# Spreading the users of a shared PSUM bank over the slots of a hand-scheduled attention and FFN kernel

## The chip, the cores and the metric

One core of a Trainium2 chip runs the whole program. The metric is the device time of one execution in microseconds; the median of several runs counts.

## The reference, cut to what matters

A block of attention and feed-forward over 16 batches of 512 tokens of width 128, 16 heads of width 8, in float32:

```python
x = embedded                                   # (16, 512, 128)
xn = layernorm(x)
q, k, v = xn @ Wq.T + bq, xn @ Wk.T + bk, xn @ Wv.T + bv     # per head: (512, 8)
p = softmax(q @ k.T / sqrt(512)) * triu(ones)  # mask after the softmax
a = layernorm(xn + p @ v) * gamma + beta
x = x + layernorm(a)                           # called y in the kernel
h = gelu(ternary_linear(layernorm(x), w_up))   # 512 wide, exact gelu; divides by the rms of its input
x = x + layernorm(ternary_linear(h, w_down))
```

## The kernel before

Every engine runs its own list of instructions, and all lists are written out by one clock of slots. Batch b has the slots 32 b to 32 b + 31 for its scores. `due(n, offset)` names the batch for which slot n is `offset` slots behind that batch's start, so `if due(n, -70) is not None: q_project(...)` puts the projection of q 70 slots ahead of the batch's first score. The pieces of some four batches interleave, so that every 32 slots the same pattern comes again. Below, "slot 6" means all slots that are 6 modulo 32. Inside one slot an engine works in the order of the `slot(n)` function of its block. Between engines only semaphores hold the order; a piece that is early waits at the head of its engine's list, and all that stands behind it waits too.

In each slot TensorE makes two fills of PSUM for two heads each, with bfloat16 operands: a maximum fill (`max_unit`, L354: queries on the partitions, 24 slots ahead of the scores), whose row maxima VectorE takes (L696), and a score fill (`score_unit`, L340: keys on the partitions, minus the maximum by two more rows of the operands), whose exp ScalarE takes (L603). GpSimd cuts the diagonal block of the exp (`mask`, L890), and four slots later TensorE sums values and denominators into the bank `sums` in two halves of a step (`sum_step`, L380 to L391). The fills share a ring of three buffers (`FILLS`, `ring_of`, `wait_ring`): each fill waits until the reader of the third fill before it is done. The two up fills of the feed-forward (L364, slots `U0`, `U1`; read by the GELU, L587) go through the same ring. In the order of the ring the score fill of slot n waits for the row maximum of slot n-1, and the maximum fill of slot n for the exp of slot n-2.

One further bank, `misc`, serves everything else in turn: the transposes of xn and xr (L397), the projections q, k and v (L414, L419, L425), the two transposes of the shift, i.e. of the negated row maxima (L403), the four pieces of the down projection (L441) and the sums of squares of h (L452). `take_misc` makes each user wait for the reader of the one before.

Around that, per batch: VectorE clamps xnT, adds the bias of v, splits the row maxima into two bfloat16 parts (`split_shift`, L739 and L741), transposes the sums, inverts the denominators (`invert`, L752) and takes all statistics. ScalarE normalises (L517), copies q and k out (L548 to L562), copies values, shifts, xrT and the down result, squares h (L593). GpSimd splits q and k into three bfloat16 parts in steps mid, left and low (L896, L901, L906) and makes the reciprocal roots, of which `rs_c` (L955 to L982) is what ScalarE's normalisation of xr waits for. SyncE's queue stores the parts to DRAM (`parts_out`, L232), and `rows_in` (L240) loads them back as q_rows and k_rows once the scores of two batches before are over; the next `parts_out` waits until these loads have landed.

Of the kernel before, what the change touches and what calls it, by code (L numbers as in the profile page):

```python
# [13 lines left out]
P = 128  # L14
# [26 lines left out]
U0, U1 = 71, 72  # L41
# [47 lines left out]
def build(nc, x, wq, bq, wk, bk, wv, bv, gamma, beta, w_up, w_down, out):  # L89
    with ExitStack() as ctx:  # L90
# [3 lines left out]
        def sem(name):  # L94
# [60 lines left out]
        hT = sb("hT", [P, FT, S])  # L155
        h2 = sb("h2", [P, FT, S])
# [12 lines left out]
            v_placed v_copied mid_done mid_left low_done parts_stored rows_loaded""".split()  # L169
# [5 lines left out]
            h2_done ssq_ready ssq_copied msq_done rmsh_done rmsh_eps sqh_done  # L175
# [25 lines left out]
        def _(sp):  # L201
# [70 lines left out]
            def slot(n):  # L272
                if due(n, -104) is not None:
                    x_load(due(n, -104))
                    if due(n, -104) == 0:
                        rest_of_setup()
                if due(n, -74) is not None:
                    xn_store(due(n, -74))
                if due(n, -60) is not None:
                    parts_out(due(n, -60), 0, Q_PART)  # L280
                if due(n, -56) is not None:
                    parts_out(due(n, -56), 1, K_PART)
                if due(n, -32) is not None:
# [19 lines left out]
        def _(pe):  # L303
# [142 lines left out]
            def square_sums(b):  # L446
                take_misc(sm["ssq_copied"], b + 1)
                wait(pe, sm["h2_done"], FT * (b + 1))
                blocks = h2[:, :, :].rearrange("p f (t g r) -> p f g t r", t=T, g=4)
                for f in range(FT):  # L450
                    for g in range(4):
                        last = nc.tensor.matmul(misc[32 * g:32 * g + 32, 0:P], ones[:, 0:32], blocks[:, f, g],  # L452
                                                start=f == 0, stop=f == FT - 1)
                last.then_inc(sm["ssq_ready"], 1)

            def slot(n):
                if max_at(n):
                    max_unit(*max_at(n))
                if due(n, U1) is not None:
                    up_fill(due(n, U1), 1)  # L460
                late = step_at(n) and step_at(n)[1] % (STEPS // 2) == 0 and step_at(n)[2] == 0
                if step_at(n) and not late:
                    sum_step(*step_at(n))
                if due(n, -74) is not None:
                    xn_transpose(due(n, -74))
                if due(n, -70) is not None:
                    q_project(due(n, -70))
                if due(n, -68) is not None:
                    k_project(due(n, -68))
                if due(n, -66) is not None:  # L470
                    v_project(due(n, -66))
# [4 lines left out]
                if due(n, 69) is not None:  # L476
                    xr_transpose(due(n, 69))
                for t, at in enumerate((75, 76, 78, 79)):
                    if due(n, at) is not None:
                        down(due(n, at), t)  # L480
                if due(n, 80) is not None:
                    square_sums(due(n, 80))
                if score_at(n):
                    score_unit(*score_at(n))
                if late:
                    sum_step(*step_at(n))
# [10 lines left out]
        def _(act):  # L497
# [47 lines left out]
            def q_high(b):  # L545
                wait(act, sm["q_ready"], b + 1)
                wait(act, sm["parts_stored"], 12 * DMA * b)
                nc.scalar.activation(parts[:, 0, 0, :], misc[:, :], ACT.Identity, bias=bias[:, 0:1], scale=1.0)  # L548

            def q_whole(b):  # L550
                wait(act, sm["low_done"], 2 * b - 1)
                nc.scalar.activation(qk[:, 0, :], misc[:, :], ACT.Identity, bias=bias[:, 0:1], scale=1.0  # L552
                                     ).then_inc(sm["q_copied"], 1)

            def k_high(b):
                wait(act, sm["k_ready"], b + 1)
                wait(act, sm["parts_stored"], 12 * DMA * b)
                nc.scalar.activation(parts[:, 0, 1, :], misc[:, :], ACT.Identity, bias=bias[:, 1:2], scale=1.0)

            def k_whole(b):  # L560
                wait(act, sm["low_done"], 2 * b)
                nc.scalar.activation(qk[:, 1, :], misc[:, :], ACT.Identity, bias=bias[:, 1:2], scale=1.0  # L562
                                     ).then_inc(sm["k_copied"], 1)
# [18 lines left out]
            def gelu(b):  # L582
                wait(act, sm["t_ready"], b)
                wait(act, sm["h2_done"], FT * b)
                for n in range(2):
                    wait(act, sm["up_ready"], 2 * b + n + 1)
                    nc.scalar.activation(hT[:, 2 * n:2 * n + 2, :], ring_of("up", b, n)[:, :, :], ACT.Gelu  # L587
                                         ).then_inc(sm["gelu_done"], 1)
# [17 lines left out]
            def slot(n):  # L606
# [7 lines left out]
                if due(n, -70) is not None:  # L614
                    q_high(due(n, -70))
                if due(n, -69) is not None:
                    q_whole(due(n, -69))
                if due(n, -68) is not None:
                    k_high(due(n, -68))
                if due(n, -67) is not None:  # L620
                    k_whole(due(n, -67))
# [19 lines left out]
                for f, at in enumerate((73, 74, 75, 78)):  # L641
                    if due(n, at) is not None:
                        square(due(n, at), f)
                if due(n, 79) is not None:
                    t_copy(due(n, 79))
# [8 lines left out]
        def _(dve):  # L654
# [81 lines left out]
            def split_shift(b, g):  # L736
                wait(dve, sm["max_done"], UNITS * b + UNITS // 2 * (g + 1))
                wait(dve, sm["shift_ready"], 2 * b + g - 1)
                nc.vector.tensor_copy(shift[g][:, 0], neg_max[:, 8 * g:8 * g + 8, :]).then_inc(sm["shift_hi"], 1)  # L739
                wait(dve, sm["shift_hi"], 2 * b + g + 1)  # L740
                nc.vector.tensor_tensor(shift[g][:, 1], neg_max[:, 8 * g:8 * g + 8, :], shift[g][:, 0],  # L741
                                        ALU.subtract).then_inc(sm["shift_lo"], 1)
                wait(dve, sm["shift_lo"], 2 * b + g + 1)
# [38 lines left out]
            def slot(n):  # L782
# [13 lines left out]
                if due(n, -8) is not None:  # L796
                    split_shift(due(n, -8), 0)
# [20 lines left out]
                for half, at in enumerate((48, 50)):  # L818
# [11 lines left out]
                if due(n, 81) is not None:  # L830
                    square_sums(due(n, 81))
# [19 lines left out]
        def _(pool):  # L851
# [42 lines left out]
            def split_mid(b, n):  # L894
                wait(pool, sm[("q_copied", "k_copied")[n]], b + 1)
# [87 lines left out]

            def d_root(b):
# [25 lines left out]
            def slot(n):  # L1010
# [8 lines left out]
                if due(n, -67) is not None:  # L1019
# [41 lines left out]
                if due(n, 82) is not None:  # L1061
                    d_root(due(n, 82))
                if due(n, 83) is not None:
                    d_square(due(n, 83))
                if due(n, 91) is not None:
                    d_scale(due(n, 91))
                if n == SETUP:
# [25 lines left out]
```

## Time and profile before

| | us |
|---|---|
| median of 3 runs (1124.18 to 1134.43) | 1129.62 |
| the profiled execution | 1124.26 |
| its span | 1122.5 |
| busy in the span: TensorE, weight loads beside it | 905.8, 349.0 |
| VectorE, ScalarE, GpSimd | 826.7, 776.5, 616.5 |

The span is the stretch from the first to the last recorded instruction. Busy times of engines overlap; busy time of weight loads overlaps TensorE's. A matmul's end is modelled, and successive matmuls overlap, so that the distance of their starts says more than their lengths.

### The profile page before, as it was taken

The numbers are of one execution on the slowest core, as the hardware profiler recorded it, in microseconds if no ns is written. First come the engines' busy times: TensorE is split into PE (matmuls) and PEld (weight loads), VectorE is DVE, ScalarE is ACT, GpSimd is POOL, SyncE is SP. The second block draws the span as 40 slices with busy tenths as digits, with TensorE's granted clock in tenths as the row PEclk, the third lists the DMA queues.
The fourth block names the chain that finished last, engine by engine and source line by source line (L and its number), as shares of the span: only waits on it lengthen the run. The fifth ranks groups of instructions, "written<-read, shape, count | busy, mean of one in ns | idle before, by whom it ended". The sixth has DMA issues, their size and how long they took to land.

```text
span 1122.5 us, 24412 instructions
## 1 busy us (share of the span) xinstructions
PE 905.8 (81%) x9197; PEld 349.0 (31%) x9197; DVE 826.7 (74%) x1489; ACT 776.5 (69%) x1059; POOL 616.5 (55%) x1185
## 2 busy tenths in 40 slices
PE   3357888888989888888889888888988888898844
PEld 1112222332323232332324233332323233333322
DVE  2498897787786878788786878878787878786221
ACT  2115767877777777777777777776877777777842
POOL 6414364665665555656564555656565565454642
PEclk9998999999999999999999999999999999999976
DMA  3525151506142241605142151605134060401000
GB/s 109 84 77 123 31 124 31 124 22 134 29 78 68 59 105 30 133 22 111 37 87 75 44 120 31 133 21 100 45 73 92 21 134 12 78 3 30 21 1 19
DMA packets 100645, 74.91 MB, mean 67 GB/s; under 512 B 8488, under 2 KB 100392, under 8 KB 100520
## 3 DMA queue, kind: packets, MB, share of 16 engines
q1 hardware_dynamic: 100528, 73.36, 30.2%
q8 instruction: 72, 1.18, 0.5%
q14 instruction: 45, 0.37, 0.1%
HBM read 39.19 MB, written 34.08 MB: 65 GB/s over the span
## 4 chain that ended last, share of the span: by engine, by line
PE 43%; ACT 19%; DVE 17%; issue 14%; DMA 3%; POOL 3%; SPq 1%; ACTq 0%; POOLq 0%; DVEq 0%
DVE neg_max L696 11%; ACT probs L603 8%; PE ring L340 8%; PE sums L380 6%; PE misc L441 6%; PE ring L364 6%; PE ring L354 4%; PE sums L391 3%; PE sums L385 2%; DMA k_rows<-part_dram 2%; ACT xr L517 2%; PE misc L397 2%; ACT a_out L517 2%; PE misc L414 2%; PE misc L425 2%
## 5 line engine op out<-in xcount | busy, mean ns | idle before, releaser
L696 DVE TENSOR_REDUCE neg_max<-ring 128x2 f32<-128x1024 f32 x512 | 614.7, 1215 | 180.0 <-PE ring L354 178.4
L603 ACT ACTIVATE probs<-ring 128x1024 f32<-128x1024 f32 x512 | 519.2, 1023 | 220.4 <-PE ring L340 215.7
L890 POOL TENSOR_SCALAR_AFFINE_SELECT diag<-probs 128x256 f32<-128x256 f32 x512 | 209.8, 410 | 384.6 <-ACT probs L603 383.9
L354 PE MATMUL ring<-k_rows,q_rows 48*128 48x512 bf16 x1024 | 201.2, 391 | 33.8 <-ACT probs L603 21.4
L340 PE MATMUL ring<-q_rows,k_rows 50*128 50x512 bf16 x1024 | 200.3, 388 | 26.6 <-DVE neg_max L696 24.4
L380 PE MATMUL sums<-probs,v_one 128*32 128x512 f32 (+3 forms) x2048 | 191.8, 446 | 8.6 <-issue 4.1
L391 PE MATMUL sums<-probs,v_one 128*32 128x128 f32 (+2 forms) x1536 | 119.6, 383 | 0.0
L340 PEld LDWEIGHTS ring<-q_rows,k_rows 50*128 50x128 bf16 x1024 | 49.1, 93 | 194.4 <-issue 91.2
L385 PE MATMUL sums<-diag,v_only 128*32 128x128 f32 x2048 | 107.7, 282 | 1.4 <-POOL diag L890 1.4
L354 PEld LDWEIGHTS ring<-k_rows,q_rows 48*128 48x128 bf16 x1024 | 49.8, 94 | 119.5 <-ACT probs L603 64.3
L441 PE MATMUL misc<-downT,hT 128*128 128x128 f32 x512 | 72.5, 286 | 4.2 <-ACT hT L587 3.0
L441 PEld LDWEIGHTS misc<-downT,hT 128*128 128x128 f32 x512 | 61.5, 191 | 37.9 <-issue 36.0
L364 PE MATMUL ring<-xrT,upT 128*128 128x512 f32 x128 | 66.5, 648 | 8.1 <-ACT xrT L580 8.1
L380 PEld LDWEIGHTS sums<-probs,v_one 128*32 128x32 f32 x2048 | 40.8, 108 | 94.8 <-issue 84.0
L385 PEld LDWEIGHTS sums<-diag,v_only 128*32 128x32 f32 x2048 | 45.7, 108 | 67.2 <-issue 60.6
L896 POOL TENSOR_TENSOR parts<-qk,parts 128x512 bf16<-128x512 f32 x32 | 37.1, 1159 | 27.8 <-ACT qk L552 27.8
L391 PEld LDWEIGHTS sums<-probs,v_one 128*32 128x32 f32 x1536 | 40.8, 109 | 21.8 <-issue 21.8
L593 ACT ACTIVATE h<-hT 128x512 f32<-128x512 f32 x64 | 39.6, 627 | 0.0
L702 DVE BATCH_NORM_STATS2 stat_b<-a_out 128x6 f32<-128x128 f32 x64 | 15.1, 277 | 32.0 <-POOL a_out L940 32.0
L517 ACT ACTIVATE xn<-x_in,rs 128x128 f32<-128x128 f32 x64 | 27.6, 488 | 15.7 <-POOL rs L884 15.7
L901 POOL TENSOR_TENSOR qk<-qk,parts 128x512 f32<-128x512 f32 x32 | 37.2, 1164 | 0.3
L906 POOL TENSOR_TENSOR parts<-qk,parts 128x512 bf16<-128x512 f32 x32 | 37.0, 1158 | 0.3
(116 smaller groups left out, 1001.2 us busy)
## 6 DMA issues: line engine op xcount, KB each, us to landing
part_dram<-parts SPq DMA_DIRECT2D x192, 128.0 KB, 2.4
q_rows<-part_dram SPq DMA_DIRECT2D x32, 384.0 KB, 6.0
k_rows<-part_dram SPq DMA_DIRECT2D x32, 384.0 KB, 9.7
x_in<-in_L_attn_embedded_dram SPq DMA_DIRECT2D x16, 256.0 KB, 3.1
xn_dram<-xn SPq DMA_DIRECT2D x16, 256.0 KB, 2.4
xn_res<-xn_dram SPq DMA_DIRECT2D x16, 256.0 KB, 3.1
x_res<-in_L_attn_embedded_dram SPq DMA_DIRECT2D x16, 256.0 KB, 2.8
out_dram<-o_sb SPq DMA_DIRECT2D x16, 256.0 KB, 9.4
```

The source lines that it names most:

```text
L340: last = nc.tensor.matmul(ring_of("score", b, s)[:, hp, :], k_rows[b % 2][r:r + ROWS_M, pair, kt * P:(kt + 1) * P], q_rows[b % 2][r:r + RO ...
L354: last = nc.tensor.matmul(ring_of("max", b, u)[:, hp, :], q_rows[b % 2][r:r + ROWS, pair, qt * P:(qt + 1) * P], k_rows[b % 2][r:r + ROWS, ...
L364: last = nc.tensor.matmul(ring_of("up", b, n)[:, f % 2, :], upT[:, f * P:(f + 1) * P], xrT[:, :], start=True, stop=True)
L380: nc.tensor.matmul(sums[32 * j:32 * j + 32, kt * P:], v_one[b % 2][:, kt, i, 8, :], probs[n + j // 2][:, j % 2, kt * P:], start=first, sto ...
L385: last = nc.tensor.matmul(sums[32 * j:32 * j + 32, kt * P:(kt + 1) * P], v_only[b % 2][:, kt, i, 4 * g + j, :], diag[n + j // 2][:, j % 2, :],
L391: last = nc.tensor.matmul(sums[32 * j:32 * j + 32, 0:kt * P], v_one[b % 2][:, kt, i, 4 * g + j, :], probs[n + j // 2][:, j % 2, 0:kt * P], ...
L441: last = nc.tensor.matmul(misc_t[:, t, :], hT[:, f, t * P:(t + 1) * P], downT[:, f, :], start=f == 0, stop=f == FT - 1)
L517: last = nc.scalar.activation(dst[:, t, :], src[:, t, :], ACT.Identity, bias=r[:, 3, t:t + 1], scale=r[:, 1, t:t + 1])
L593: nc.scalar.activation(h2[:, f, :], hT[:, f, :], ACT.Square).then_inc(sm["h2_done"], 1)
L603: nc.scalar.activation(probs[s % RING][:, :, :], ring_of("score", b, s)[:, :, :], ACT.Exp, scale=INV_SQRT_S).then_inc(sm["exp_done"], 1)
L696: nc.vector.tensor_reduce(neg_max[:, 2 * (u // T):2 * (u // T) + 2, u % T], ring_of("max", b, u)[:, :, :], AX_X, ALU.max, negate=True).the ...
L890: nc.gpsimd.affine_select(out=diag[s % RING][:, :, :], in_=probs[s % RING][:, :, kt * P:(kt + 1) * P], compare_op=ALU.is_ge, fill=0.0, bas ...
```

## The change

It moves pieces to other slots, on five engines, and gives four of them another form.

- TensorE: the transposes of xn from 74 slots ahead of the batch to 73, q, k, v from 70, 68, 66 to 69, 67, 65, xr from slot 69 to 70, two of the down pieces from 76 and 79 to 77 and 80, the sums of squares from 80 to 82, the two up fills from 71 and 72 to 72 and 73. The two halves of the first sums step of eight are done together in the second half's slot.
- ScalarE: q and k are first copied out whole in float32 (`whole`), which frees the bank, and rounded to bfloat16 from that copy one slot later (`high`); before, both were read from the bank, the rounding first. Two of the four squares of h stay, two go to GpSimd. A GELU of one column is put ahead of the wait for the up fill; the table load goes with it.
- VectorE: the first split of the shift one slot earlier; its rounding is a maximum of the operand with itself, two inputs, instead of a copy; the maximum of the denominators with a constant has the tensor as a second input too.
- GpSimd: the six split steps from 67, 62, 61, 60, 59, 57 slots ahead to 66, 64, 62, 61, 60, 59, and the two squares, in slots 76 and 77.
- SyncE: the parts are stored 61 and 58 slots ahead instead of 60 and 56.

```diff
-U0, U1 = 71, 72
+U0, U1 = 72, 73
...
-                if due(n, -60) is not None:
-                    parts_out(due(n, -60), 0, Q_PART)
-                if due(n, -56) is not None:
-                    parts_out(due(n, -56), 1, K_PART)
+                if due(n, -61) is not None:
+                    parts_out(due(n, -61), 0, Q_PART)
+                if due(n, -58) is not None:
+                    parts_out(due(n, -58), 1, K_PART)
...
-                late = step_at(n) and step_at(n)[1] % (STEPS // 2) == 0 and step_at(n)[2] == 0
-                if step_at(n) and not late:
-                    sum_step(*step_at(n))
+                if step_at(n):
+                    b, w, half = step_at(n)
+                    if w % (STEPS // 2):
+                        sum_step(b, w, half)
+                    elif half == 1:
+                        sum_step(b, w, 0)
+                        sum_step(b, w, 1)
...
-                for t, at in enumerate((75, 76, 78, 79)):
+                for t, at in enumerate((75, 77, 78, 80)):
...
-                if due(n, 80) is not None:
-                    square_sums(due(n, 80))
+                if due(n, 82) is not None:
+                    square_sums(due(n, 82))
...
+            def whole(b, n):
+                wait(act, sm[("q_ready", "k_ready")[n]], b + 1)
+                wait(act, sm["low_done"], 2 * b - 1 + n)
+                nc.scalar.activation(qk[:, n, :], misc[:, :], ACT.Identity, bias=bias[:, n:n + 1], scale=1.0
+                                     ).then_inc(sm[("q_copied", "k_copied")[n]], 1)
+
+            def high(b, n):
+                wait(act, sm[("q_copied", "k_copied")[n]], b + 1)
                 wait(act, sm["parts_stored"], 12 * DMA * b)
...
+                nc.scalar.copy(parts[:, 0, n, :], qk[:, n, :]).then_inc(sm["high_done"], 1)
...
                 wait(act, sm["t_ready"], b)
-                wait(act, sm["h2_done"], FT * b)
+                wait(act, sm["h2p_done"], 2 * b)
+                nc.scalar.activation(warm[:, :], ones[:, 0:1], ACT.Gelu)
                 for n in range(2):
...
-                for f, at in enumerate((73, 74, 75, 78)):
+                for f, at in ((0, 74), (2, 75)):
                     if due(n, at) is not None:
                         square(due(n, at), f)
...
-                nc.vector.tensor_copy(shift[g][:, 0], neg_max[:, 8 * g:8 * g + 8, :]).then_inc(sm["shift_hi"], 1)
+                nc.vector.tensor_tensor(shift[g][:, 0], neg_max[:, 8 * g:8 * g + 8, :], neg_max[:, 8 * g:8 * g + 8, :],
+                                        ALU.max).then_inc(sm["shift_hi"], 1)
...
-                nc.vector.tensor_scalar(inv_den[:, :, :], sums_t[g][:, :, :, HD], DEN_MIN, None, ALU.max
-                                        ).then_inc(sm["den_done"], 1)
+                nc.vector.scalar_tensor_tensor(inv_den[:, :, :], sums_t[g][:, :, :, HD], DEN_MIN,
+                                               sums_t[g][:, :, :, HD], ALU.max, ALU.max).then_inc(sm["den_done"], 1)
...
+            def square(b, f):
+                wait(pool, sm["gelu_done"], 2 * b + f // 2 + 1)
+                wait(pool, sm["ssq_ready"], b)
+                nc.gpsimd.tensor_tensor(h2[:, f, :], hT[:, f, :], hT[:, f, :], ALU.mult).then_inc(sm["h2p_done"], 1)
...
-                if due(n, -67) is not None:
-                    split_mid(due(n, -67), 0)
+                if due(n, -66) is not None:
+                    split_mid(due(n, -66), 0)
+                if due(n, -64) is not None:
+                    split_left(due(n, -64), 0)
                 if due(n, -62) is not None:
-                    split_left(due(n, -62), 0)
+                    split_low(due(n, -62), 0)
                 if due(n, -61) is not None:
-                    split_low(due(n, -61), 0)
+                    split_mid(due(n, -61), 1)
                 if due(n, -60) is not None:
-                    split_mid(due(n, -60), 1)
+                    split_left(due(n, -60), 1)
                 if due(n, -59) is not None:
-                    split_left(due(n, -59), 1)
-                if due(n, -57) is not None:
-                    split_low(due(n, -57), 1)
+                    split_low(due(n, -59), 1)
```

## Rows read from the trace of the kernel before

**Rows 1.** Stretch of one period: its length, busy (count) of PE, PEld, DVE, ACT, POOL.

```profile
528.23:592.05 63.82, 55.05 (x574) 21.23 (x575) 51.10 (x93) 48.44 (x67) 37.61 (x74) 1.00 0.33 72
```

**Rows 2.** What PE waited for in that period: us in total, times, longest.

```profile
PE ring L354 <- ACT probs L603: 1.5, 3, 1.1
PE ring L340 <- DVE neg_max L696: 1.2, 3, 0.6
PE misc L397 <- ACT xn L517: 1.0, 1, 1.0
PE misc L425 <- ACT qk L562: 0.9, 1, 0.9
PE misc L452 <- ACT t_sb L598: 0.8, 1, 0.8
PE misc L397 <- ACT xr L517: 0.7, 1, 0.7
PE misc L419 <- ACT qk L552: 0.7, 1, 0.7
PE misc L414 <- ACT shiftT L575: 0.6, 1, 0.6
PE ring L364 <- ACT xrT L580: 0.5, 1, 0.5
```

**Rows 3.** The page's group of the exp: busy us, mean ns, idle before it.

```profile
L603 ACT ACTIVATE probs<-ring 128x1024 f32<-128x1024 f32 x512 | 519.2, 1023 | 220.4 <-PE ring L340 215.7
```

**Rows 4.** Timeline of the DMA queue (start us, us, line, what).

```profile
196.50 0.85 SPq L240 DMA_DIRECT2D q_rows<-part_dram  x2
...
515.03 0.86 SPq L240 DMA_DIRECT2D q_rows<-part_dram  x2
...
527.18 7.74 SPq L232 DMA_DIRECT2D part_dram<-parts  x12
...
897.94 0.84 SPq L240 DMA_DIRECT2D q_rows<-part_dram  x2
```

**Rows 5.** Timeline of ACT in the period of rows 1.

```profile
530.32 1.28 ACT L587 ACT_TABLE_LOAD   x1 [1.21 <-PE ring L364]
531.61 1.94 ACT L587 ACTIVATE hT<-ring 128x1024 f32<-128x1024 f32 x2
...
554.57 0.70 ACT L569 COPY v_one<-v_only 128x256 f32<-128x256 f32 x2
...
585.49 0.87 ACT L517 ACTIVATE xr<-y,rs_c 128x128 f32<-128x128 f32 x2
```

**Rows 6.** Timeline of PE in that period.

```profile
530.15 0.39 PE L354 MATMUL ring<-k_rows,q_rows 48*128 48x512 bf16 x2
530.47 1.98 PE L364 MATMUL ring<-xrT,upT 128*128 128x512 f32 x4
...
553.93 0.85 PE L391 MATMUL sums<-probs,v_one 128*32 128x384 f32 x8
...
554.95 0.38 PE L354 MATMUL ring<-k_rows,q_rows 48*128 48x512 bf16 x2
```

**Rows 7.** Timeline of POOL in that period.

```profile
528.15 1.16 POOL L906 TENSOR_TENSOR parts<-qk,parts 128x512 bf16<-128x512 f32 x1
...
578.79 0.41 POOL L890 TENSOR_SCALAR_AFFINE_SELECT diag<-probs 128x256 f32<-128x256 f32 x1 [1.96 <-ACT probs L603]
...
584.64 0.20 POOL L982 TENSOR_TENSOR rs_c<-rs_c 128x4 f32<-128x4 f32 x1
```

**Rows 8.** Timeline of DVE in that period.

```profile
528.16 1.19 DVE L739 CAST shift<-neg_max 128x32 bf16<-128x32 f32 x1
529.38 0.33 DVE L741 TENSOR_TENSOR shift<-neg_max,shift 128x32 bf16<-128x32 f32 x1
...
530.58 1.23 DVE L696 TENSOR_REDUCE neg_max<-ring 128x2 f32<-128x1024 f32 x1 [0.35 <-PE ring L354]
...
564.59 0.19 DVE L741 TENSOR_TENSOR shift<-neg_max,shift 128x32 bf16<-128x32 f32 x1
```

More of the change, by code:

```diff
@@ L155, in build @@
         hT = sb("hT", [P, FT, S])
+        warm = sb("warm", [P, 1])
         h2 = sb("h2", [P, FT, S])
@@ L168, in build @@
             xn_stored xnT_ready xnT_copied q_ready q_copied k_ready k_copied v_ready v_added
-            v_placed v_copied mid_done mid_left low_done parts_stored rows_loaded""".split()
+            v_placed v_copied high_done mid_done mid_left low_done parts_stored rows_loaded""".split()
         names += """scoresT_ready exp_done masked summed scores_ready max_done
@@ L174, in build @@
             statc mvc epsc powc mulc addc invc rsc xr_done xrT_ready xrT_copied up_ready gelu_done
-            h2_done ssq_ready ssq_copied msq_done rmsh_done rmsh_eps sqh_done
+            h2_done h2p_done ssq_ready ssq_copied msq_done rmsh_done rmsh_eps sqh_done
             t_ready t_copied statd mvd vard_done rsd o_done stored""".split()
@@ L447, in square_sums @@
                 take_misc(sm["ssq_copied"], b + 1)
-                wait(pe, sm["h2_done"], FT * (b + 1))
+                wait(pe, sm["h2_done"], 2 * (b + 1))
+                wait(pe, sm["h2p_done"], 2 * (b + 1))
                 blocks = h2[:, :, :].rearrange("p f (t g r) -> p f g t r", t=T, g=4)
@@ L460, in slot @@
                     up_fill(due(n, U1), 1)
-                late = step_at(n) and step_at(n)[1] % (STEPS // 2) == 0 and step_at(n)[2] == 0
-                if step_at(n) and not late:
-                    sum_step(*step_at(n))
[L464 to L471, printed above, removed]
+                if step_at(n):
[5 more added lines that the diff above has]
+                        sum_step(b, w, 1)
+                if due(n, -73) is not None:
+                    xn_transpose(due(n, -73))
+                if due(n, -69) is not None:
+                    q_project(due(n, -69))
+                if due(n, -67) is not None:
+                    k_project(due(n, -67))
+                if due(n, -65) is not None:
+                    v_project(due(n, -65))
                 if due(n, -7) is not None:
@@ L475, in slot @@
                     shift_transpose(due(n, 9), 1)
-                if due(n, 69) is not None:
-                    xr_transpose(due(n, 69))
-                for t, at in enumerate((75, 76, 78, 79)):
+                if due(n, 70) is not None:
+                    xr_transpose(due(n, 70))
+                for t, at in enumerate((75, 77, 78, 80)):
                     if due(n, at) is not None:
                         down(due(n, at), t)
-                if due(n, 80) is not None:
-                    square_sums(due(n, 80))
+                if due(n, 82) is not None:
+                    square_sums(due(n, 82))
                 if score_at(n):
                     score_unit(*score_at(n))
-                if late:
-                    sum_step(*step_at(n))
                 if due(n, U0) is not None:
@@ L543, in norm_c @@
                 normalise(xr, y[b % 2], rs["c"], half, "xr_done")
-            def q_high(b):
-                wait(act, sm["q_ready"], b + 1)
-                wait(act, sm["parts_stored"], 12 * DMA * b)
[L548 to L563, printed above, removed]
+            def whole(b, n):
[5 more added lines that the diff above has]
+                wait(act, sm[("q_copied", "k_copied")[n]], b + 1)
+                wait(act, sm["parts_stored"], 12 * DMA * b)
+                nc.scalar.copy(parts[:, 0, n, :], qk[:, n, :]).then_inc(sm["high_done"], 1)
             def copy_values(b):
@@ L613, in slot @@
                         norm_x(due(n, at), half)
[L614 to L619, printed above, removed]
-                if due(n, -67) is not None:
-                    k_whole(due(n, -67))
+                for which, at in enumerate((-69, -67)):
+                    if due(n, at) is not None:
+                        whole(due(n, at), which)
+                for which, at in enumerate((-68, -66)):
+                    if due(n, at) is not None:
+                        high(due(n, at), which)
                 if due(n, -67) == 0:
@@ L640, in slot @@
                     xr_copy(due(n, 70))
-                for f, at in enumerate((73, 74, 75, 78)):
+                for f, at in ((0, 74), (2, 75)):
                     if due(n, at) is not None:
                         square(due(n, at), f)
-                if due(n, 79) is not None:
-                    t_copy(due(n, 79))
+                if due(n, 80) is not None:
+                    t_copy(due(n, 80))
                 if n == SETUP:
@@ L795, in slot @@
                     v_add(due(n, -65))
-                if due(n, -8) is not None:
-                    split_shift(due(n, -8), 0)
+                if due(n, -9) is not None:
+                    split_shift(due(n, -9), 0)
                 if due(n, 7) is not None:
@@ L817, in slot @@
                     aggregate("a", due(n, 41))
-                for half, at in enumerate((48, 50)):
+                for half, at in enumerate((49, 50)):
                     if due(n, at) is not None:
@@ L829, in slot @@
                     aggregate("c", due(n, 61))
-                if due(n, 81) is not None:
-                    square_sums(due(n, 81))
+                if due(n, 82) is not None:
+                    square_sums(due(n, 82))
                 for half, at in enumerate((86, 89)):
@@ L894, in split_mid @@
             def split_mid(b, n):
-                wait(pool, sm[("q_copied", "k_copied")[n]], b + 1)
+                wait(pool, sm["high_done"], 2 * b + n + 1)
                 nc.gpsimd.tensor_tensor(parts[:, 1, n, :], qk[:, n, :], parts[:, 0, n, :], ALU.subtract
@@ L1018, in slot @@
                     bias_of("1", due(n, -79))
-                if due(n, -67) is not None:
-                    split_mid(due(n, -67), 0)
+                if due(n, -66) is not None:
+                    split_mid(due(n, -66), 0)
+                if due(n, -64) is not None:
+                    split_left(due(n, -64), 0)
                 if due(n, -62) is not None:
-                    split_left(due(n, -62), 0)
+                    split_low(due(n, -62), 0)
                 if due(n, -61) is not None:
-                    split_low(due(n, -61), 0)
+                    split_mid(due(n, -61), 1)
                 if due(n, -60) is not None:
-                    split_mid(due(n, -60), 1)
+                    split_left(due(n, -60), 1)
                 if due(n, -59) is not None:
-                    split_left(due(n, -59), 1)
-                if due(n, -57) is not None:
-                    split_low(due(n, -57), 1)
+                    split_low(due(n, -59), 1)
                 if due(n, -23) is not None:
@@ L1060, in slot @@
                     c_bias(due(n, 66))
-                if due(n, 82) is not None:
-                    d_root(due(n, 82))
                 if due(n, 83) is not None:
-                    d_square(due(n, 83))
+                    d_root(due(n, 83))
+                if due(n, 84) is not None:
+                    d_square(due(n, 84))
                 if due(n, 91) is not None:
                     d_scale(due(n, 91))
+                for f, at in ((1, 76), (3, 77)):
+                    if due(n, at) is not None:
+                        square(due(n, at), f)
                 if n == SETUP:
```

## The prediction

> **What bounds the kernel now.** I read the busy shares by stretch first. In one period of a batch, 63.82 us, TensorE is busy 55.05, VectorE 51.10, ScalarE 48.44 and GpSimd 37.61 [rows 1]. TensorE is the fullest, yet it stands still for 63.82 - 55.05 = 8.77 us: what is lost is lost in handing over. So the second view is what TensorE waited for in that period [rows 2]. Nine rows make 7.9 us, three waits of 0.4 and less the rest. They are of three kinds. First the shared bank misc: xn 1.0 and xr 0.7 (ScalarE still normalises what TensorE is to transpose), q 0.7 and k 0.9 (ScalarE still copies them out), t_sb 0.8, shiftT 0.6, and xrT 0.5 (a copy that must be over before the next fill). Together 5.2 us; each is a piece in the slot right behind its releaser. Then exp, 1.5 us, one wait of it 1.1. Then row maxima, 1.2.
>
> Two rules of the three ring buffers matter below: the score fill of slot n needs the row maximum of slot n-1, the maximum fill of slot n the exp of slot n-2. With a row maximum of 1.2 us [rows 8] and an exp of 1.0 [rows 3], TensorE can run only about a slot ahead of either.
>
> The third view is the DMA queue: the loads of q_rows of batches 3 and 14 are issued at 196.50 and 897.94 [rows 4], so 11 whole periods take 701.4 us, 63.8 each. What a period gains counts eleven times; the rest of the span has only parts of it.
>
> **The change part by part.**
>
> *Misc users spread out.* The transposes of xn and xr, q, k, v, two down pieces and the square sums each get a slot more behind their releaser. A slot is 63.82/32 = 2.0 us, longer than any of these waits, so xn, xr, q, k, t_sb, shiftT and a short one for the split shift go: 1.0 + 0.7 + 0.7 + 0.9 + 0.8 + 0.6 + 0.4 = 5.1 us. Copying q and k out whole and rounding them from SBUF afterwards keeps ScalarE's number of operations, and only frees the bank earlier; the rounding's wait for the stored parts was over long before. The first sums step of each half, a slot later, frees the other short waits, 0.5.
>
> *The 0.5 for xrT* goes by half. The first up fill now stands behind slot 8's score, and the ring lets it start when exp 7 is over, which on ScalarE stands behind the xrT copy. I keep 0.25 (between 0 and the 0.5 of now).
>
> *GELU table early: nothing in the steady state.* The load starts at 530.32 after 1.21 us of waiting for the first up fill [rows 5], and so looks like 1.28 us on the path. But the second GELU needs the second up fill, which runs from 530.47 for 1.98, to 532.45 [rows 6]. The two GELUs run from 531.61 for 1.94 [rows 5]: the second starts near 532.6, a tenth after its data. An early load makes the first GELU early and leaves the second, the exp table load behind it and the next exp where they are. So 1.0 of the 1.1 us wait for exp stays. In the drained end, where no exp follows, the load's 1.3 us are gained once.
>
> *Two squares to GpSimd.* ScalarE loses two operations, GpSimd gains two of some 1.16 us, by its two-input step of the same 128x512 [rows 7]. In slots 12 and 13 GpSimd has only masks beside them, and a mask is wanted two slots behind its exp; that slack hides them. Without it each would hold a sums step by up to 1.2. I take 0.
>
> *VectorE's casts and denominators.* The cast takes 1.19 us in this group of heads, starting 0.01 after a GpSimd step of 1.16 [rows 7, 8] and ending with it: it waits for GpSimd. The nearest row for the new form is the subtraction behind it, 0.33 here and 0.19 in the other group [rows 8]. So a cast gives back between 0 (it waits just the same) and 1.0, the denominators' maximum the same. They fall into slots 7 and 4, where by my count TensorE waits for ScalarE and not for VectorE, so I credit 0 and charge 0.
>
> The Trainium skill (SBUF — State Buffer, section "SBUF: two separate sides") says that a GpSimd operation which reads SBUF and a VectorE operation with two SBUF inputs lock each other out for a whole instruction. That speaks against this part, as the new forms have two such inputs. The trace leans its way: the two-input subtraction took 0.33 where GpSimd's mask had followed its step, 0.19 elsewhere. By the rule the casts go on waiting; the second rival prices that from rows.
>
> **What comes late next.** I went through the 32 slots of the new order with the two ring rules, operations as long as recorded, and 0.4 us from a fill's start to its reader's (530.15 to 530.58 [rows 6, 8]). New idle time of TensorE:
> - Slots 18 to 21. The square sums now hold up score 18, and ScalarE copies the values (0.70 [rows 5]) right behind that exp. From score 18 on ScalarE needs 0.4 + 1.0 + 0.6 + 0.9 = 2.9 us until exp 19 ends. TensorE needs 2.1 until it wants slot 21: a score 0.2, then slot 19 with a maximum fill of 0.3 (530.15 to 530.47) and sums and score of 1.0 (553.93 to 554.95 [rows 6]), then slot 20's 0.5 without sums. That leaves 0.8, of which 0.1 passes under the last matmul: 0.7.
> - Slots 23 to 27. Clamping xnT and splitting the first shift now share VectorE's slot 23, and ScalarE normalises in 23 and 24. Between 0 (VectorE has nothing more in slot 24) and 1.2 (it stays a row maximum late): 0.55.
> - Slot 6. GpSimd's chain for rs_c ends at 584.64 + 0.20, 0.65 us ahead of its use at 585.49 [rows 5, 7]. Now two more split steps stand ahead of it (mid and low of q; left was there): 2 x 1.16 = 2.3. An idle 1.96 before a mask there [rows 7] may take them up. So ScalarE waits between 0 (2.3 is under 1.96 + 0.65) and 1.7 (2.3 - 0.65). The slots before are to get shorter, which eats the idle time: I take 1.0. Behind that wait stands exp 4, and for it maximum fill 6, which has some 0.25 to spare: 0.75.
> - Slot 4, behind the transpose of the sums: 0.3 of the 1.2 us for row maxima, between 0 and 0.6.
> - Slot 8. q_rows and k_rows of the next batch are issued at 515.03, when score 31 is done, and have landed at 527.18, when the queue goes on to the parts behind them [rows 4]. The first maximum fill that reads them starts at 530.15, 3.0 us later [rows 6]. Now the first up fill (1.98) stands behind that fill instead of ahead of it, and waits of 1.0 to 1.7 between score 31 and it go (xr, row maxima), 0.75 coming: some 0.2 to spare. A longer transfer in some periods makes TensorE wait; I take 0.2 on average, between 0 and 1.
>
> Idle after: 1.0 + 0.25 + 0.7 + 0.55 + 0.75 + 0.3 + 0.2 = 3.75, against 8.77. That is **5.0 us less per period**, 58.8.
>
> **Sum.** 11 x 5.0 = 55. In the two periods before batch 3 only the projections' part counts (1.0 + 0.7 + 0.9 + 0.6 + 0.4 less 0.55, some 3 each): 6. In the two behind, without projections, t_sb, xr and the first sums steps, 2.3 each with a little for row maxima: 4.6. The half period after them 1, the end 1.3. Together 68. The profiled execution took 1124.26 (span 1122.5), so 1056. The runs shown have a median of 1129.62, 5.4 above it; I add half of that for the new median: **1059**.
>
> **Rivals.**
> - *GpSimd and the loads cost more* (0.18). The rs_c wait is 1.7, the loads cost 1.0, masks come 0.5 late: 0.7 + 0.8 + 0.5 = 2 of the 5.0 are lost, 11 x 3 + 13 = 46, with the 3 for the median 1081. For it: GpSimd's slots 30 to 5 become nearly full. Against: its idle 1.96 there.
> - *The new VectorE forms wait like the old* (0.3, a part of the forecast's case). A microsecond in slots 4 and 7, where VectorE then reaches TensorE by 0.3: 11 x 0.3, 1062. This is the rule cited above.
> - *Nearly all waits go* (0.12): only GELU's and half of xrT's stay. 7 a period: 1124 - 77 - 13 + 3 = 1037.
> - *No change* (0.06): what TensorE no longer waits for in misc it waits for in row maxima. VectorE at 51 of 64 us speaks against it.
> - *Slower* (0.04): GpSimd's chain up to rs_c. If VectorE holds up the split steps in it, as one of them now holds up the cast, norm_c waits, with exp 4 behind it and TensorE behind that. From 6 us of wait it takes more than the 5.0 that the spread gives; at 7.5 a period loses 1.5 net: 1124 + 16 + 3 = 1143. Against: the chain's steps show 1.16, no sign of being held.
>
> **How the numbers follow.** The forecast, 1045 to 1075, has 0.60; the others stand above. The range takes in most of the first rival and part of the third: 1040 to 1092. A measurement of this kernel tells about 1%, 11 us, from no change. Faster by more has 0.60 + 0.18 + 0.12 = 0.90, within it 0.06, slower 0.04.
>
> **What would show it.** In the changed kernel's profile: a period near 58.8 us; no waits in misc for q, k, t_sb, xn and shiftT; one of about 1 us of a maximum fill for exp behind the GELUs still there; the GELU table loaded early and the second GELU still released by the second up fill; xr waiting for rs_c by about 1 us; the first maximum fill of a batch starting within half a microsecond of the landing of k_rows. Wrong would be no wait for rs_c, a period set by row maxima, sums that wait for masks, or an early load that shortens the wait for exp.

## The result and the profile after

The changed kernel takes 1063.56 us in the median of 4 runs (1061.16 to 1065.88), against 1128.94 of the kernel before, a ratio of 0.942 with a 95% interval of 0.937 to 0.947. Forecast were 1059 and a range of 1040 to 1092. The profiled execution took 1064.95 with a span of 1063.2.

One whole period, between the issues of two loads of q_rows, with the columns of [rows 1]:

```profile
489.08:548.39 59.31, 54.26 (x576) 21.46 (x574) 51.61 (x93) 47.38 (x66) 39.87 (x76) 1.00 0.37 78
```

It is 4.5 us shorter than the 63.82 of [rows 1], forecast 5.0. TensorE stands still for 59.31 - 54.26 = 5.05 us instead of 8.77. What it waits for there (answering to [rows 2]: us in total, times, longest):

```profile
PE ring L341 <- DVE neg_max L690: 2.9, 4, 1.4
PE ring L355 <- ACT probs L599: 1.8, 2, 1.1
PE ring L355 <- DVE sums_t L742: 0.2, 1, 0.2
```

No row of misc is left; the six of [rows 2] are gone, and so is the up fill's wait for xrT. The exp kept its wait of 1.1. But row maxima, forecast at 0.3 apart from the first shift's slots, now take 2.9. The timeline of TensorE around slots 2 to 7 shows three of these four:

```profile
493.91 0.39 PE L341 MATMUL ring<-q_rows,k_rows 50*128 50x512 bf16 x2 [1.42 <-DVE neg_max L690]
...
496.17 0.39 PE L341 MATMUL ring<-q_rows,k_rows 50*128 50x512 bf16 x2 [0.33 <-DVE neg_max L690]
...
502.12 0.39 PE L341 MATMUL ring<-q_rows,k_rows 50*128 50x512 bf16 x2 [0.75 <-DVE neg_max L690]
502.35 0.38 PE L355 MATMUL ring<-k_rows,q_rows 48*128 48x512 bf16 x2
```

What VectorE does there, in its own timeline of the next period: a pair of last sums (`final`, which adds up the result o_sb) took 1.54 us, z (the head outputs, divided by their denominators) 1.44.

```profile
546.19 1.51 DVE L772 SCALAR_TENSOR_TENSOR o_sb<-t_sb,rs_d,y 128x128 f32<-128x128 f32 x2
...
550.48 1.54 DVE L772 SCALAR_TENSOR_TENSOR o_sb<-t_sb,rs_d,y 128x128 f32<-128x128 f32 x2
551.95 3.47 DVE L690 TENSOR_REDUCE neg_max<-ring 128x2 f32<-128x1024 f32 x3
...
558.79 1.44 DVE L755 TENSOR_TENSOR z<-sums_t,inv_den 128x256 f32<-128x256 f32 x1
...
562.54 0.19 DVE L733 TENSOR_TENSOR shift<-neg_max 128x32 bf16<-128x32 f32 x1
```

And GpSimd beside it:

```profile
546.29 1.25 POOL L891 TENSOR_TENSOR parts<-qk,parts 128x512 bf16<-128x512 f32 x1
...
550.69 1.19 POOL L896 TENSOR_TENSOR qk<-qk,parts 128x512 f32<-128x512 f32 x1
...
558.80 1.16 POOL L901 TENSOR_TENSOR parts<-qk,parts 128x512 bf16<-128x512 f32 x1
```

Each of the three long VectorE entries has a split step starting within about 0.2 us of it, and ends 0.1 to 0.3 us after that step. In the kernel before no split step stood beside the last sums, and the one in z's slot (524.32 to 525.47) was all but over when z started at 525.41, for 0.41 us. The groups by line say it for the whole run, the first fence before, the second after (busy us, mean ns):

```profile
L777 DVE SCALAR_TENSOR_TENSOR o_sb<-t_sb,rs_d,y 128x128 f32<-128x128 f32 x64 | 23.0, 403 | 3.2 <-POOL rs_d L1007 3.2
L760 DVE TENSOR_TENSOR z<-sums_t,inv_den 128x256 f32<-128x256 f32 x32 | 13.8, 430 | 0.0
```

```profile
L772 DVE SCALAR_TENSOR_TENSOR o_sb<-t_sb,rs_d,y 128x128 f32<-128x128 f32 x64 | 39.9, 667 | 3.2 <-POOL rs_d L1007 3.2
L755 DVE TENSOR_TENSOR z<-sums_t,inv_den 128x256 f32<-128x256 f32 x32 | 24.6, 770 | 0.0
```

So the casts stopped colliding with GpSimd, and the last sums and z began to.

There is a second difference. Most periods of the changed kernel last 59.3 us, two last 61.3. In these two TensorE's granted clock averages 0.94. Stretches of 2 us within the first of them (columns as in rows 1, the number behind POOL is the clock):

```profile
370.00:372.00 2.00, 0.75 (x8) 0.32 (x12) 2.00 (x3) 0.42 (x2) 1.92 (x5) 0.96 1.13 168
372.00:374.00 2.00, 2.00 (x12) 0.28 (x6) 2.00 (x3) 0.83 (x2) 2.00 (x5) 0.50 1.15 174
374.00:376.00 2.00, 1.73 (x10) 0.30 (x10) 1.77 (x3) 2.00 (x4) 2.00 (x3) 0.50 1.13 167
376.00:378.00 2.00, 2.00 (x18) 0.53 (x12) 1.97 (x4) 1.34 (x3) 1.86 (x3) 0.50 0.90 166
378.00:380.00 2.00, 2.00 (x16) 0.57 (x12) 1.61 (x3) 1.02 (x1) 0.64 (x3) 0.83 0.26 70
```

From about 372 to 378 the clock is at 0.50, the lower of its two levels, 1.2 of 2.4 GHz. Ahead of it stands the 1.42 us wait of slot 2. The two periods together cost 4 us.

### The profile page after: what moved, and what is told of

The parts are those of the page before. It is cut to its first block, busy times and chain, and to the rows that moved or that the text cites. A ratio compares the mean times of both kernels' runs of the same rounds, so it can differ in the third digit from the quotient of the medians.

```text
span 1063.2 us, 24458 instructions
## 1 busy us (share of the span) xinstructions
PE 903.9 (85%) x9197; PEld 353.6 (33%) x9197; DVE 832.7 (78%) x1489; ACT 760.1 (71%) x1043; POOL 650.9 (61%) x1217
## 3 DMA queue, kind: packets, MB, share of 16 engines
q8 instruction: 72, 1.18, 0.5%
## 4 chain that ended last, share of the span: by engine, by line
PE 45%; DVE 25%; issue 10%; ACT 9%; POOL 5%; DMA 4%; SPq 2%; POOLq 0%; ACTq 0%; DVEq 0%
DVE neg_max L690 16%; PE sums L381 9%; PE ring L341 7%; PE ring L355 6%; PE ring L365 6%; PE misc L442 6%; ACT probs L599 5%; PE sums L392 3%; DVE o_sb L772 3%; DMA k_rows<-part_dram 3%; PE sums L386 3%; ACT a_out L521 1%; PE misc L420 1%; PE misc L415 1%; DVE z L755 1%
## 5 line engine op out<-in xcount | busy, mean ns | idle before, releaser
L355 PE MATMUL ring<-k_rows,q_rows 48*128 48x512 bf16 x1024 | 203.4, 395 | 45.8 <-ACT probs L599 28.8
L381 PE MATMUL sums<-probs,v_one 128*32 128x512 f32 (+3 forms) x2048 | 194.4, 452 | 1.0 <-ACT probs L599 0.7
L386 PEld LDWEIGHTS sums<-diag,v_only 128*32 128x32 f32 x2048 | 49.4, 109 | 83.7 <-issue 54.5
L891 POOL TENSOR_TENSOR parts<-qk,parts 128x512 bf16<-128x512 f32 x32 | 38.1, 1191 | 27.9 <-ACT parts L558 27.9
L583 ACT ACTIVATE hT<-ring 128x1024 f32<-128x1024 f32 x32 | 32.4, 1016 | 18.9 <-PE ring L365 18.9
L772 DVE SCALAR_TENSOR_TENSOR o_sb<-t_sb,rs_d,y 128x128 f32<-128x128 f32 x64 | 39.9, 667 | 3.2 <-POOL rs_d L1007 3.2
L982 POOL TENSOR_TENSOR h<-hT 128x512 f32<-128x512 f32 x32 | 33.3, 1040 | 14.6 <-ACT hT L583 14.6
```

What stands on the lines that cost most here:

```text
L355: last = nc.tensor.matmul(ring_of("max", b, u)[:, hp, :], q_rows[b % 2][r:r + ROWS, pair, qt * P:(qt + 1) * P], k_rows[b % 2][r:r + ROWS, ...
L381: nc.tensor.matmul(sums[32 * j:32 * j + 32, kt * P:], v_one[b % 2][:, kt, i, 8, :], probs[n + j // 2][:, j % 2, kt * P:], start=first, sto ...
L386: last = nc.tensor.matmul(sums[32 * j:32 * j + 32, kt * P:(kt + 1) * P], v_only[b % 2][:, kt, i, 4 * g + j, :], diag[n + j // 2][:, j % 2, :],
L772: last = nc.vector.scalar_tensor_tensor(o_sb[:, t, :], t_sb[:, t, :], rs_d[:, 4, t:t + 1], y[b % 2][:, t, :], ALU.mult, ALU.add)
```

## The experiments

Times are medians; ratios are to the kernel before, run on the same chip.

**1. Without the early table load.**

```diff
-                nc.scalar.activation(warm[:, :], ones[:, 0:1], ACT.Gelu)
```

> The changed kernel without the GELU of one column, so that the table load comes after the wait for the first up fill again. Theory of the prediction (the second GELU waits for the second up fill, so an early load is hidden): within 0.3 us per period of the changed kernel, 1061 to 1067 us, and the maximum fill behind the GELUs waits 1.0 to 1.2 us for exp as it does now. Rival (the load lies on the path): 1.28 us more per period in 15 periods, about 1080 us.

1064.35 us, ratio 0.944 (0.941 to 0.947): no difference from the changed kernel. Why can be read from ScalarE's timeline of the changed kernel. The load and the column are over at 506.2, the first GELU runs at once, and the second waits 0.81 us for the second up fill:

```profile
504.73 1.28 ACT L580 ACT_TABLE_LOAD   x1
506.02 0.20 ACT L580 ACTIVATE warm<-ones 128x1 f32<-128x1 f32 x1
506.13 1.01 ACT L583 ACTIVATE hT<-ring 128x1024 f32<-128x1024 f32 x1
507.95 1.02 ACT L583 ACTIVATE hT<-ring 128x1024 f32<-128x1024 f32 x1 [0.81 <-PE ring L365]
```

**2. VectorE's former forms in the changed kernel.** Cast and one-tensor maximum come back (the two `-` forms of the diff).

> The changed kernel with VectorE's former cast and former maximum of the denominators. Theory A (what counts is which GpSimd step stands beside them, and in the new slots none of 1.16 us does): cast and denominators stay at 0.2 to 0.4 us, the time at 1061 to 1068 us. Rival (the forms themselves wait for GpSimd wherever it is busy): 0.8 to 1.0 us more for one or both per period on VectorE, in a stretch where TensorE waits for it, 1073 to 1085 us.

1062.43, ratio 0.943 (0.939 to 0.947). The cast's mean is 0.18 us, the denominators' 0.27. In its new slot the old cast collides with nothing either. The denominators are held only a little in one group of heads (0.30 us against 0.17 in the other), and for 1.10 and 1.14 us in two periods at the lower clock, where the new form takes 1.13 and 1.19: theory A.

**3. Last sums and z apart from the split steps.**

```diff
-                for half, at in enumerate((94, 96)):
+                for half, at in enumerate((93, 97)):
...
-                if due(n, 37) is not None:
-                    scale_z(due(n, 37), 1)
+                if due(n, 38) is not None:
+                    scale_z(due(n, 38), 1)
```

> The changed kernel with three VectorE steps moved out of the slots of GpSimd's split steps: the halves of the last sum from slots 94 and 96 to 93 and 97, z of the second half from 37 to 38. Same work. Theory (the moved split steps lock out the two-input steps of VectorE, and that is why TensorE waits 1.42 and 0.75 us for row maxima in slots 2 and 7): each o_sb pair falls from 1.5 to about 0.7 us, z from 1.44 to 0.41, both waits go and leave at most 0.7 us for the chain of rs_c: 1.5 to 2.2 us less per period, 1038 to 1049 us. Rival (VectorE is full in these slots whatever stands beside it): the waits move, 1060 to 1068 us.

1048.89, ratio 0.930 (0.928 to 0.932), 1.4% under the changed kernel. The last sums fall to a mean of 0.444 us, z to 0.539; not wholly to their least, as the second pair still meets the end of a step, and the denominators, which were not moved, now take 0.83 instead of 0.33 in one group. What TensorE waits for in a period of 58.31 us:

```profile
PE ring L355 <- ACT probs L599: 2.2, 3, 1.1
PE ring L341 <- DVE neg_max L690: 0.9, 2, 0.5
PE ring L355 <- DMA k_rows<-part_dram: 0.4, 1, 0.4
```

Row maxima have gone from 2.9 to 0.9, and two waits that the prediction had named have come out from behind them: the loads of k_rows, and in ScalarE's timeline the chain of rs_c:

```profile
427.56 0.88 ACT L521 ACTIVATE xr<-y,rs_c 128x128 f32<-128x128 f32 x2 [0.59 <-POOL rs_c L977]
```

All whole periods of the profiled execution have a clock of 1.00. Most last 58.21 us, 1.1 less than in the changed kernel and not the 1.5 to 2.2 expected; of the 14.9 us that the eleven periods gained together, 4 are those at the lower clock. So the time came out as expected, but the gain per period was overestimated.

**4. Only the spread.** The changed kernel without the early load, with the former VectorE forms and all four squares on ScalarE (slots 74, 75, 76, 79).

> Only the spread of the slots (misc users, up fills, split steps, q and k copied out whole first): old VectorE forms, no early table load, all four squares on ScalarE. Theory of the prediction (the spread gives the whole gain, the three other parts nothing): 1061 to 1072 us. Rival (the other parts carry a part of the gain, about 1 us per period each): 1085 us or more.

1063.76, ratio 0.944 (0.941 to 0.947). A period at full clock lasts 59.31 us, as in the changed kernel. The spread of the slots is the whole gain; the three other parts are worth nothing measurable together.

**5. GpSimd's split steps in their former slots**, the rest as changed.

```diff
-                if due(n, -66) is not None:
-                    split_mid(due(n, -66), 0)
-                if due(n, -64) is not None:
-                    split_left(due(n, -64), 0)
+                if due(n, -67) is not None:
+                    split_mid(due(n, -67), 0)
                 if due(n, -62) is not None:
-                    split_low(due(n, -62), 0)
+                    split_left(due(n, -62), 0)
...
```

(q's low part and k's three go back to 61, 60, 59 and 57 ahead in the same way.)

> The changed kernel with GpSimd's six split steps back in their former slots (67, 62, 61, 60, 59, 57 ahead), so that none stands in slots 30 and 0 beside the last sums. Theory (the moved split steps lock VectorE out): o_sb pairs fall from 1.5 to 0.7 us, the wait of 1.42 us in slot 2 goes, and with it the stretches at the lower clock; z, denominators or shift in slots 4 to 7 are still held by up to 1.2 us: 1042 to 1056 us. Rival (VectorE is full in slots 30 to 3 whatever stands beside it): 1060 to 1068 us.

1047.80, ratio 0.931 (0.927 to 0.935). The last sums take 0.351 us in the mean. z still meets a split step, in slot 5, and is held:

```profile
429.49 1.45 DVE L755 TENSOR_TENSOR z<-sums_t,inv_den 128x256 f32<-128x256 f32 x1
433.25 0.42 DVE L733 TENSOR_TENSOR shift<-neg_max 128x32 bf16<-128x32 f32 x1
```

This time nothing of VectorE moved, only GpSimd, and the wait in slot 2 is gone all the same. In a period of 57.77 us the row maxima that TensorE waits for are down from 2.9 us to

```profile
PE ring L341 <- DVE neg_max L690: 0.8, 2, 0.4
```

one of 0.41 in slot 7, behind the held z, and one of 0.43 in slot 25. All whole periods have a clock of 1.00. So the new slots of the split steps, a part of the change, cost some 16 us: a quarter of what the change gained.

**6. The same with VectorE's former forms.**

> The same, and VectorE's former cast and former maximum of the denominators, which now stand beside split steps again. If two-input forms are locked out as the one-tensor forms are: the same lengths and the same time as with the new forms within 6 us. If the new forms run beside GpSimd: cast and denominators at 0.2 to 0.35 us there and 1.2 us here, 1 to 2 us more per period on VectorE, 6 to 20 us longer than with the new forms.

1046.07, ratio 0.930 (0.925 to 0.934): no difference from experiment 5. The cast there:

```profile
435.41 0.40 DVE L733 CAST shift<-neg_max 128x32 bf16<-128x32 f32 x1
```

It takes 0.40 us against 0.42 for the two-input form in the same slot; where no split step stands beside them they take 0.18 and 0.19. Only one of each is held longer, 1.18 and 1.20 us, ahead of the whole periods. So both forms of the cast wait alike, and what decides is what stands beside them. With 0.2 us at stake the equal time alone would not tell the forms apart, and the denominators, expected beside split steps here, meet none in either run (means of 0.19 and 0.23); for them the lengths in experiment 2 say the same.

**7. k and v right behind their releaser.**

```diff
-                if due(n, -67) is not None:
-                    k_project(due(n, -67))
-                if due(n, -65) is not None:
-                    v_project(due(n, -65))
+                if due(n, -68) is not None:
+                    k_project(due(n, -68))
+                if due(n, -66) is not None:
+                    v_project(due(n, -66))
```

> The changed kernel with the projections of k and v one slot earlier on TensorE, right behind the slot in which ScalarE copies q and k out; nothing else moves. Theory (each wait for misc stands by itself and comes back with its place): waits of 0.6 to 0.8 and 0.8 to 1.0 us for qk in every period, 1.2 to 1.7 us more per period in 14 or so, 1078 to 1090 us. Rival (what is lost there is slack that a later wait would have taken): under 0.5 us per period, 1060 to 1070 us.

1088.09, ratio 0.965 (0.962 to 0.969), 2.3% over the changed kernel. The two waits are back:

```profile
PE misc L426 <- ACT qk L552: 0.8, 1, 0.8
PE misc L420 <- ACT qk L552: 0.5, 1, 0.5
```

The period is 61.22 us, 1.9 more than 59.31 at full clock and above the 1.2 to 1.7 expected. The two rows make 1.3 of it; TensorE is busy 0.4 longer (54.67), and its waits for exp are 0.3 longer. Two pieces one slot off are worth nearly 40% of the change's gain.

**8. A first combination**: experiment 3, with the copy of values from 14 slots ahead to 13, q's low split behind the bias of rs_c within its slot, and the first statistics of the down result in slot 88.

> A version to beat both: last sums and z apart from the split steps as before, ScalarE's copy of the values one slot later (away from the square sums), the low split of q behind the bias of rs_c in the same slot, and the first statistics of the down result from slot 86 to 88. Theory: the wait of 0.7 us for exp in slot 21 goes, the one of 0.45 in slot 6 turns into a wait for the loads of k_rows, the one of 0.43 in slot 25 shrinks: 0.7 to 1.2 us less per period than with the steps apart alone, 1030 to 1041 us. Rival (these waits are passed on to the next slot): 1045 to 1050 us.

1045.68, ratio 0.927 (0.924 to 0.931). That is 3 us under experiment 3, not clear of it, and above what was expected. The wait in slot 21 fell only from 0.71 to 0.51, so the copy had made only 0.2 of it; that the square sums ahead of score 18 make the rest, as the prediction had it, is not shown, as no run moves them alone. The other two waits did what was expected: the one in slot 6 turned into one of 0.25 for the loads of k_rows, the one in slot 25 fell to 0.23. A period lasts 57.88 us, 0.3 less than in experiment 3 and not 0.7 to 1.2. The expectation was wrong in that size.

**9. k's split steps moved behind z and the shift**, q's back in their former slots; the copy of values and the statistics as in 8; k's parts stored accordingly later.

```diff
...
+                if due(n, -56) is not None:
+                    split_left(due(n, -56), 1)
+                if due(n, -54) is not None:
+                    split_low(due(n, -54), 1)
```

> A version to beat the others: the changed kernel with q's split steps in their former slots, k's left and low steps moved on to slots 8 and 10 (56 and 54 ahead), behind VectorE's z and shift, k's parts stored 53 ahead, the copy of the values one slot later and the first statistics of the down result in slot 88. Theory (two-input steps of VectorE are free when no split step stands beside them): z at 0.41, the wait of 0.41 us in slot 7 and 0.2 us of the exp wait in slot 21 go, a short wait for the loads of k_rows may come: a period of 57.0 to 57.5 us, 1036 to 1043 us. Rival (that stretch is bound by the loads of k_rows): the gain there is given back at the first maximum fill, 1044 to 1048 us.

1038.76 (1036.97 to 1040.87), ratio 0.922 (0.920 to 0.923), the best of all: 2.3% under the changed kernel. z and the last sums run at their least:

```profile
L772 DVE SCALAR_TENSOR_TENSOR o_sb<-t_sb,rs_d,y 128x128 f32<-128x128 f32 x64 | 19.6, 351 | 3.2 <-POOL rs_d L1007 3.2
L755 DVE TENSOR_TENSOR z<-sums_t,inv_den 128x256 f32<-128x256 f32 x32 | 13.2, 411 | 0.0
```

In a stretch of 57.5 us, about a period, TensorE waits 2.0 us for exp, 0.5 for the loads of k_rows and 0.2 for row maxima. The eleven whole periods last 57.7 us in the mean, a little more than expected: in some of them the loads cost 1 us, so that a part of what the rival named came about.

**10. The same without the three other parts.**

> The same without the three other parts of the change: old VectorE forms, no early table load, four squares on ScalarE. Theory (these three parts are worth nothing once the slots are spread): within 5 us of the version with them. Rival (with fewer waits left they begin to count): 6 us or more longer.

1040.35, ratio 0.923 (0.921 to 0.924), the same within the spread of the runs.

## Why the prediction came out as it did

*The spread.* Right, mechanism and most of the size: all waits in misc went, experiment 4 shows that nothing else carried the gain, and experiment 7 that the waits of k and v come back with the place.

*The first up fill* was forecast to wait 0.25 for exp 7. It doesn't.

*The early table load.* Right: the second GELU waits for the second up fill in the changed kernel, the 1.1 us wait for exp stays, and experiment 1 takes the load back for no loss.

*Squares on GpSimd, and VectorE's forms*, credited with nothing, gave nothing (experiments 2, 4, 6, 10). The two-input form of the cast waits for GpSimd as the cast does: 0.42 and 0.40 us beside a split step in experiments 5 and 6, at most 1.20 and 1.18. That two-input forms wait for a GpSimd step is the rule of the Trainium skill (SBUF — State Buffer, section "SBUF: two separate sides") that spoke against them; these lengths, and z's 1.44, agree with it. The reason for the nothing was in part wrong, though: TensorE was to wait for ScalarE and not for VectorE in slots 4 and 7, and it does wait for row maxima there, 0.33 and 0.75.

*What comes late next.* Slots 18 to 21 had 0.7 us forecast and show 0.71. Slots 23 to 27 had 0.55 and show 0.43. Slot 4 had 0.3 and shows 0.33 with 0.18 behind it. **The step that failed is the one for slots 2 and 6 to 7.** The prediction put a wait for rs_c there, worth 0.75 us of TensorE, and 0.2 for the loads of k_rows. In the changed kernel rs_c is ready at 496.20 and xr starts at 496.59 without waiting; k_rows have landed at 500.84 and are first read at 502.35. In their place VectorE is late, 1.42 and 0.75 us. "No wait for rs_c" and "a period set by row maxima" were the prediction's own signs of being wrong: the first came about, and row maxima are the largest wait. Two terms had been put at nothing without a reason. The collision with GpSimd was weighed only for the operations whose form changed, not for the two-input operations that stay as they are and get a moved split step beside them. And TensorE had waited for a row maximum in slot 2 before the change too, while the prediction kept of the 1.2 us only the 0.3 of slot 4:

```profile
519.00 0.39 PE L340 MATMUL ring<-q_rows,k_rows 50*128 50x512 bf16 x2 [0.64 <-DVE neg_max L696]
```

Experiments 3 and 5 show the collision from both sides: moving VectorE's steps away, or GpSimd's, takes the 1.42 away. Of the 0.75 in slot 7, 0.41 stay in experiment 5, where z is still held, and nothing in experiment 9, where it is not.

Experiment 3 also shows that waits for rs_c and for the loads were near, and hidden behind the one that was missed: ScalarE waits 0.59 us for rs_c there, TensorE 0.35 for the loads in the period shown, though not in most. What rs_c costs TensorE stays open. In experiment 3 it waits 0.45 us for exp in slot 6, but it does so in experiment 5 too, where ScalarE never waits for rs_c in a whole period.

*The sum.* Idle time was to be 3.75 us. It is 5.05, of which the list names 4.9: the forecast lost 2.2 (slots 2 and 7) and had 1.2 too much (0.75 + 0.25 + 0.2). TensorE's busy time fell by 0.8 too, which was not counted; why is not shown (in experiment 3, with less waiting still, it is 54.6 again). So a period gained 4.5 instead of 5.0. Issues of q_rows for batches 3 and 14 now stand 656.45 us apart, from

```profile
188.47 0.85 SPq L241 DMA_DIRECT2D q_rows<-part_dram  x2
...
844.92 0.84 SPq L241 DMA_DIRECT2D q_rows<-part_dram  x2
```

against 701.4 before [rows 4]: 45 us, that is 11 x 4.5 less the 4 us at the lower clock. The rest of the span was to give 13 and gave 59.3 - 45 = 14.3. The time lies 4.6 us above the forecast, and that it is so close is partly luck: the wait that was missed stood where smaller ones were expected, and the allowance of 2.7 us for the median was not needed. The profiled execution itself, 1064.95, lies 9 us above the 1056 forecast for it.

*Open.* The lowered clock follows the 1.42 us wait where it appears, but only in two of the whole periods of the profiled execution (three in those of experiments 1, 2 and 4), though the wait is in each; experiment 7 has a wait of 1.22 there and all its whole periods between 197 and 870 at a clock of 1.00. Nor is it shown that the clock never falls without that wait: one execution each of experiments 5 and 6 (1051.79 and 1054.43 us) has a lower mean clock than the others, and its trace was not kept. Why one period falls and the next doesn't was not settled. Nor were the up to 1.05 us of idle behind the GELUs attacked.

## What to carry to other kernels

Where pieces of many chains share one bank, a piece in the slot right behind its releaser costs a wait at each hand-over, here 0.5 to 1.0 us; a slot of distance, here 2 us, removed it, and how far each piece is from its releaser can be read off the list of waits before any engine's share is looked at. When GpSimd's tensor steps are moved, list what VectorE does with two tensors in SBUF in the new slots, not only in the old: the collision moves along. And a load hoisted ahead of a wait gains only if the last operation behind it waited for the load; look at the second of two operations, not at the first.

## What was not expected of the hardware

A wait of TensorE of 1.4 us between otherwise full stretches was in some periods followed by about 6 us at the lower clock, which cost 2.0 us, more than the wait itself. And a VectorE operation with two tensors in SBUF was held for nearly a whole GpSimd step when the two started together: z of 0.41 us took 1.44 with its split step starting 0.01 us after it.
